# Decoder on one core: value products of four heads issued one pair of heads later in the second cross-attention

**Profiler page.** How to read it: one execution, slowest core, us unless ns; L and a number is a source line. 1 busy time by engine, 2 the same in 40 slices (tenths; PEclk the granted TensorE clock), 3 DMA queues, 4 the chain that set the end, 5 groups by cost and what they waited for, 6 DMA issues and landing times.

```text
span 2320.5 us, 27519 instructions
## 1 busy us (share of the span) xinstructions
PE 2032.3 (88%) x9777; PEld 1375.6 (59%) x9777; DVE 1521.3 (66%) x2085; ACT 896.2 (39%) x1434; POOL 91.4 (4%) x134
## 2 busy tenths in 40 slices
PE   5899998989999888999999988897777778969997
PEld 3444444456665488777777854764666665534443
DVE  2899999786767635999999342734555552056664
ACT  2544443321121134888888311312555543021221
POOL 0000000010101003000000200001000000000000
PEclk9999999999999979999999999578998889979998
DMA  5576665543232305999999410006553320300000
GB/s 187 177 215 182 195 187 165 159 178 123 84 112 74 139 1 212 358 361 359 359 360 354 144 50 1 1 2 215 186 156 117 116 66 1 149 0 5 9 5 11
DMA packets 122973, 334.91 MB, mean 144 GB/s; under 512 B 31960, under 2 KB 61388, under 8 KB 105356
## 3 DMA queue, kind: packets, MB, share of 16 engines
q1 hardware_dynamic: 114540, 309.98, 38.9%
q0 software_dynamic: 8352, 23.87, 3.1%
HBM read 270.88 MB, written 62.92 MB: 144 GB/s over the span
## 4 chain that ended last, share of the span: by engine, by line
PE 64%; DVE 16%; issue 11%; ACT 6%; DMA 2%; POOL 1%; SPq 0%; DVEq 0%; ACTq 0%
PE PS L1138 6%; PE PS L906 6%; PE PS L815 5%; PE PS L826 4%; PE PS L929 3%; PE PS L1037 3%; PE PS L1155 3%; PE PS L910 3%; DVE ARENA L1659 3%; DVE ARENA L2040 3%; DVE ARENA L1643 2%; PE PS L1059 2%; PE PS L960 2%; PE PS L1110 2%; PE PS L1117 2%
## 5 line engine op out<-in xcount | busy, mean ns | idle before, releaser
L1843 DVE TENSOR_TENSOR SPLIT<-REST,SPLIT 128x1024 fp32r<-128x1024 f32 x244 | 295.1, 1224 | 32.4 <-ACT SPLIT L1295 21.3
L1295 ACT ACTIVATE SPLIT<-REST 128x1024 fp32r<-128x1024 f32 x244 | 256.2, 1060 | 60.6 <-PE PS L933 37.5
L2040 DVE TENSOR_REDUCE ARENA<-PS 100x1 f32<-100x722 f32 x128 | 115.9, 906 | 138.4 <-PE PS L1037 137.8
L906 PE MATMUL PS<-SPLIT 128*128 128x512 f32 x640 | 172.9, 392 | 1.5 <-issue 1.5
L1427 ACT ACTIVATE SQ<-PS,ARENA 100x722 f32<-100x722 f32 x128 | 110.5, 863 | 142.1 <-DVE ARENA L2040 142.0
L1037 PE MATMUL PS<-SPLIT 128*100 128x362 f32 x512 | 132.1, 387 | 13.7 <-issue 6.7
L1138 PE MATMUL PS<-ARENA 128*128 128x512 f32 (+1 forms) x336 | 136.9, 568 | 0.7 <-ACT ARENA L1485 0.7
L906 PEld LDWEIGHTS PS<-SPLIT 128*128 128x128 f32 x640 | 121.1, 189 | 27.0 <-issue 1.8
L768 PE MATMUL PS<-ARENA,ident 128*128 128x400 f32 x256 | 103.9, 530 | 33.7 <-DVE ARENA L1659 33.7
L749 PE MATMUL PS<-ARENA 128*128 128x512 f32 (+1 forms) x288 | 131.1, 594 | 0.0
L745 PE MATMUL PS<-ARENA 128*128 128x361 f32 x384 | 127.9, 472 | 0.0
(11 more groups left out here) (293 smaller groups left out, 3643.2 us busy)
## 6 DMA issues: line engine op xcount, KB each, us to landing
REST<-in_wcr SPq DMA_DIRECT2D x120, 1024.0 KB, 5.5
ARENA<-bc_rows SPq DMA_DIRECT2D x32, 800.0 KB, 5.6
split_keys<-SPLIT SPq DMA_DIRECT2D x256, 90.2 KB, 3.4
SPLIT<-split_keys SPq DMA_DIRECT2D x8, 2888.0 KB, 10.5
ARENA<-in_ctxT SPq DMA_DIRECT2D x16, 1083.0 KB, 10.3
ARENA<-values SPq DMA_DIRECT2D x8, 1280.0 KB
values<-SQ SPq DMA_DIRECT2D x35, 256.0 KB, 4.1
ARENA<-in_wf POOLq DMA_DIRECT2D x33, 256.0 KB, 3.3
```

The source lines that it names most:

```text
L906: pe.matmul(PS[:, 2 * fh + w, :], XBK[e][part][:, n, :], CHW[slot][:, w, :], start=(n == 0 and part == 0), stop=False)
L1295: act.activation(CHW[c % 4].rearrange("p j o -> p (j o)"), CR[slot][:, c % 2 * CW:(c % 2 + 1) * CW], ACT.Copy).then_inc(ck_high, 1)
L1843: v.tensor_tensor(CLW[c % 4].rearrange("p j o -> p (j o)"), CR[slot][:, c % 2 * CW:(c % 2 + 1) * CW], CHW[c % 4].rearrange("p j o -> p (j ...
L2040: v.tensor_reduce(SX[e][:, 0, h:h + 1], score_halves(i), mybir.AxisListType.XY, ALU.max, negate=True).then_inc(nmx, 1)
```

**Starting point.**

| | before |
|---|---|
| median of 3 runs | 2323.51 us (2323.34 to 2324.13) |
| profiled execution, own time | 2322.11 us |
| profiled execution, span | 2320.5 us |
| TensorE busy | 2032.3 us (88%) |
| VectorE busy | 1521.3 us (66%) |
| ScalarE busy | 896.2 us (39%) |
| mean granted TensorE clock | 0.939 of full speed |
| first and last value product of the stage | 1628.5 and 1937.9 us |

**Computes.**

```python
def _L1_xattn_ref(x, y, Wq, bq, Wk, bk, Wv, bv, W1, b1, W2, b2):
    q = (x @ Wq + bq).reshape(B, N, NUM_HEADS, HEAD_DIM)
    k = (y @ Wk + bk).reshape(B, M, NUM_HEADS, HEAD_DIM)
    v = (y @ Wv + bv).reshape(B, M, NUM_HEADS, HEAD_DIM)
    scores = jnp.einsum('bnhd,bmhd->bhnm', q, k) * scale
    attn = jax.nn.softmax(scores, axis=-1)
    out = jnp.einsum('bhnm,bmhd->bnhd', attn, v).reshape(B, N, IMAGE_DIM)
    h = jax.nn.relu(out @ W1 + b1)
    return h @ W2 + b2
```

**Modification.** The products of a group of four heads are issued in the odd turn that follows, after both score products of that turn and before its second group of transposes, instead of at the end of the even turn before. The last four heads of a batch are done in turn 1 of the next batch (after the row sums there are copied, as both use the same PSUM bank), and the load of a batch's values waits for one more event, since its buffer is read until then.

```diff
@@ -679,7 +679,7 @@
                 sp.wait_ge(x_full, (b - 1) * H1)
                 load_keys(b, b % 2)
                 load_queries(b, b % 2)
-                sp.wait_ge(otx_full, 2 * (b - 2) + 1)
+                sp.wait_ge(otx_full, 2 * (b - 2) + 2)
                 load_values(b, b % 2)
             sp.wait_ge(mx_full, 4 * KD)
             for w in range(3):
@@ -1070,7 +1070,7 @@
 
             def xattn_tensor(b, prev, nxt, e):
                 for p in range(NP):
-                    owner, last_pair, side = (prev, NP - 1, 1 - e) if p == 0 else (b, p - 1, e)
+                    owner, last_pair = (prev, NP - 1) if p == 0 else (b, p - 1)
                     if b is not None:
                         if p == 0:
                             pe.wait_ge(s_qin[e], b * 64 + (128 - 64 * e + qin_before[e]))
@@ -1083,16 +1083,22 @@
                     if b is not None:
                         scores(b, 2 * p + 1, e)
                     if owner is not None:
+                        if p == 1 and prev is not None:
+                            pe.wait_ge(otx_free, prev * 2 + 1)
+                            values_quad(prev, KD - 1, 1 - e)
+                        elif p % 2 and p > 1:
+                            if p == 3:
+                                wait(pe, ox_norm, b)
+                                pe.wait_ge(s_cx[e], b * 16 + (32 - 16 * e))
+                            values_quad(b, p // 2 - 1, e)
                         transpose_group(owner, last_pair, 1)
                         if p == 1 and prev is not None:
                             sums_spread(prev)
                             pe.wait_ge(otx_free, prev * 2 + 2)
                         transpose_group(owner, last_pair, 2)
-                        if p % 2 == 0:
-                            if p == 2:
-                                wait(pe, ox_norm, b)
-                                pe.wait_ge(s_cx[e], b * 16 + (32 - 16 * e))
-                            values_quad(owner, last_pair // 2, side)
+                    elif p == 1 and prev is not None:
+                        pe.wait_ge(otx_free, prev * 2 + 1)
+                        values_quad(prev, KD - 1, 1 - e)
                     if p == 0 and prev is not None:
                         pe.wait_ge(rix, prev + 1)
                         pe.transpose(PS[0:H1, 6, KD * L:(KD + 1) * L], SX[1 - e][:, 2, :], ident[0:L, 0:L]).then_inc(otx_full, 1)
```

**After the run.** New time over old: 0.9647, so faster.

| | before | after |
|---|---|---|
| median time | 2323.82 us (4 runs, 2323.34 to 2325.43) | 2242.65 us (4 runs, 2238.38 to 2244.84) |
| ratio, 95% interval | | 0.9647 (0.9631 to 0.9664) |
| span of the profiled execution | 2320.5 us | 2240.8 us |
| first score maximum of the stage to first product of the MLP behind it | 1617.1 to 1942.27: 325.2 us | 1620.0 to 1863.35: 243.4 us |

The kernel is 81 us faster, and the stage of the change alone is 81.8 us shorter in the profiled executions, whose spans differ by 79.7: elsewhere little happened. VectorE's lines are six higher in the new kernel (L2046 for L2040, L2054 for L2048), ScalarE's as well (L1433 for L1427, L1424 for L1418).

A forecast was written before the change was run, and what follows sets the result against it. A chain through TensorE, ScalarE and VectorE, with TensorE waiting for copies, was taken to bound the stage, not a full engine. Saving 1.65 us per two turns, times 32 groups, gives 53 us and so 2270 us; range 2252 to 2292 us.

The forecast's parts named there:

- What bounds the stage: Whole stage: no engine is full; a chain through TensorE, ScalarE and VectorE sets the order of a 39.00 us batch.
- The wait goes, and the next scores no longer stand behind it: End of even turns: TensorE's wait for ScalarE's copies, about 1.8 us each, 56.7 us over 32 groups, should go.
- An even turn falls to the 3.4 us of an odd one: Even turns, maximum to maximum: without products and wait they should fall from 6.3 us to 3.4 us.
- An odd turn with the products takes 4.6 us: Odd turns: they get the products, some 1.2 us of TensorE at its better speed, and go from 3.4 to 4.6 us.
- 9.7 us for two turns before, 8.0 after, 1.65 us less, times 32: 53 us: Even plus odd turn: 9.7 us before, 8.0 after, 1.65 us less; over 32 groups, 53 us saved.
- The spreading of row sums in turn 1 remains as it is: Turn 1 of a batch: the spreading of row sums was taken as unchanged, with no gain or loss put on it.
- The clock: Value products at the end of even turns: 1.24 us, or 2.23 where the clock fell in the wait; granted clock 0.87.
- The way to the other side: Odd turns: products delay copies and maxima, clock stays low; 2.2 us plus some 1 us outweigh 2.9; about 2333 us; slower 0.02.

**Why the prediction was right in its mechanism and too small in its size.**

The main cause: before the change, TensorE stood for about 1.8 us at the end of every even turn, before value products whose last operands were still being copied, and everything behind it in program order stood with it, the next scores first. 32 such waits were 56.7 us, and behind 18 of them TensorE worked at a fallen clock: four score products took 1.27 to 1.52 us for 0.91, or the value products over 2 us for 1.24. With the products issued a turn later their operands are there, and both costs go. Shown by putting the wait alone back into the new kernel: 2324.05 us, for 2324.37 of the kernel before and 2242.65 of the change.

How the 81 us divide depends on the kernel in which the clock's part is measured. In the new kernel with the wait put back it is 33 us: with the same wait, and TensorE kept at work in it by 12 extra transposes, the kernel took 2290.75 us, and the other 48 are the wait itself. In the kernel before, with its waits filled in the same way, it is 20 us (2304.42 us). The first batch agrees with the 20. There the clock did not fall behind the three waits, and it was 1.00 from 1629 to 1650 us; one of them, in the kernel before:

```profile
1628.53 1.24 PE L1059 MATMUL PS<-R,ARENA 128*32 128x100 f32 x48 [2.05 <-ACT R L1418]
1629.70 0.91 PE L1037 MATMUL PS<-SPLIT 128*100 128x362 f32 x4
```

The change took 5.65 us off that batch (33.92 to 28.27), 1.9 us for each of its three groups. For 32 groups that is an estimate of 60 us for the wait alone, which leaves some 21 of the 81 to the clock.

- **What bounds the stage.** The forecast named the chain from transposes through ScalarE's copy to products and next scores, not an engine's busy time. That was right: no instruction was removed, and a batch, in the mean of the second to the eighth, went from 40.5 us to 29.9.
- **The wait goes, and the next scores no longer stand behind it.** Right. In the new trace no products of the eight batches' turns wait for a copy; a single wait of 0.6 us is left behind the last batch.
- **An even turn falls to the 3.4 us of an odd one.** This term was mis-sized: it falls to 2.89 us. The odd turn from which the 3.4 was read was itself slowed by the clock. TensorE in that turn of the kernel before:

```profile
1748.88 1.51 PE L1037 MATMUL PS<-SPLIT 128*100 128x362 f32 x4
```

  Four score products take 0.88 to 0.91 us at full speed, here 1.51. Turns 5 and 7 of the same batch took 2.90 us each, and would have shown what a turn takes when the clock is up.
- **An odd turn with the products takes 4.6 us.** 3.97 us; the same too high start, and products that add 1.08 us (3.97 - 2.89) and not 1.24. The 1.24 us were read as the cost of the products, but they are the span from the first product's start to the last one's end, and the next instructions start before that end.
- **9.7 us for two turns before, 8.0 after, 1.65 us less, times 32: 53 us.** This is the step that failed, by the size of both its terms. The two turns that were read are not the mean, and the 39.00 us that the forecast took for a batch, which seem to confirm them (a quarter is 9.75), were a window of 39 us; the batch there takes 40.93. A batch before took 40.52 us, 10.1 for two turns (from 8.9 in turns 4 and 5 to 12.25 in turns 0 and 1), and after it 29.87, 7.5 for two turns. The first difference is 0.4 us, the second 0.5, together 0.9 to 1.0 us in each of 32 groups, which is the missing 28 us and a little more, since the first batch gained only 5.65 us. Two undisturbed turns after take 6.87 us (2.90 + 3.97); most of what is above that in the 29.87 is turn 1 (6.11 us).
- **The spreading of row sums in turn 1 remains as it is.** It does, but the groups there gained most: turns 0 and 1 together went from 12.25 to 9.00 us. With only the last four heads of each batch put back, the kernel took 2269.89 us, 3.4 us for each of the eight groups.
- **The clock.** The forecast saw that the products of a group took 2.23 us for 1.24 where the clock had fallen, and then worked with durations of turns that mixed both speeds, on both sides of the sum. At full speed on both sides the difference is larger, not smaller: 1.88 us for two turns in the first batch, where the clock was 1.00 in both kernels from 1629 to 1650 us, for the 1.65 of the forecast. When the kernel before had its waits filled with extra transposes and nothing else, it took 2304.42 us, so 20 us of its time were the clock alone. The Trainium skill, in "TensorE: Matmul & The Clock Gate", section "Why this matters for your kernels", warns of idle gaps of TensorE between bursts of products, above a length that it names, because they bring back the half-rate clock. The waits here are shorter than that length, and the trace shows the clock falling all the same: with waits of about 2.05 us, put back into the new kernel, it was 0.83 in the mean of a batch, a mixture of its two levels of 1.2 and 2.4 GHz, and with the same waits filled it was 1.00 in most batches.
- **The way to the other side.** The products, ahead of two groups of transposes, would hold up the copies and so the next maxima, and the kernel would get slower (2333 us). It did not: VectorE's copy does wait 0.75 us for the transposes, but the next maximum waits for TensorE's scores, and TensorE has no gap in that stretch. With the products at the end of the odd turn, so that the copies came first, the kernel took 2243.86 us, the same.

By another order of the same steps: filling the waits of the kernel before took it from 2324.1 to 2304.4 us, moving the products with filled waits to 2290.75, and taking the waits out to 2242.65. So the place is worth some 14 us, and only where the clock is up: an odd turn then hides part of the products (3.67 us for 2.89 without them, while an even turn gets 1.12 shorter, from 5.77 to 4.65). The intervals of the two middle kernels are about 5 us to either side, and part of the 14 us may still be the clock (0.95 or 0.96 in four batches of the second to the seventh with the products in their old place, in two with the new one), so they are the least certain of these parts. With the wait idle, moving the products gave nothing, as the clock then took back what the place gave: it cost 33 us there for 20 before. That the kernel with the wait put back came out level with the kernel before is in so far a coincidence of two sizes.

**What to carry to other kernels.**

On an engine that works in program order, put a consumer whose operands pass through other engines one turn later, behind work that is ready; where exactly in that turn mattered little here, that nothing waits in front of the next producer mattered for the 81 us. Before you sum turns from a trace, look at the granted clock of the turns that you read, and take the mean over a whole period for the side before. For the side after, undisturbed turns alone are too short: here they would have given 3.26 us for two turns (10.13 less 6.87), 104 us in all, since turn 1 keeps the spreading of the row sums. A wait of TensorE can cost its length and then a lower clock behind it (48 and 33 us in the new kernel with the wait put back, some 60 and 20 in the kernel before), and filling the wait with harmless work shows the second part by itself. Check, too, that a window called a batch holds a whole one, by its count of instructions.

**What the runs showed of the hardware.**

Added work on TensorE made the kernel faster: 384 extra transposes in the waits of the kernel before, 2324.1 to 2304.42 us. With four waits of about 2 us in a batch of 40, the mean clock of the second to the seventh batch was 0.83 to 0.91; with the same waits filled, and about 1 us of each left idle, it was 0.95 to 1.00. Waits of equal length did not all bring the clock down: behind the three of the first batch, 1.78 to 2.05 us long, TensorE ran on at full speed.

A longer loop came with a price that no wait shows. With the wait put back into the new kernel and 48 extra products at each, TensorE's part of a batch had 555 matrix products of all kinds and as many weight loads, and in two of the batch starts TensorE stood idle, 5.68 us in the one shown, with 76 instruction packets in the profile for 48; with 12 transposes in their place (412 products) there were 50 packets and no such start. The Trainium skill, "Runtime: NRT & Kernel Launch", section "Instruction fetch mechanics", says that a branch to code that is no longer held makes the engine wait for a fetch, and gives TensorE room for 2,048 instructions. The kernel's loop holds two batches, and the two long starts are those of the fourth and the sixth batch, where it jumps back. By the counts above a pass of the loop has about 2,220 products and weight loads with the longer filling and 1,650 with the shorter, an estimate without the waiting instructions. The page's figure lies between the two. That the loop's length is the cause was not tested by itself.
